# One more slot in a ring of weight loads, and the split of one weight block moved from an attention into the MLP behind it

**Trace summary.** How to read it: one execution, slowest core, us unless ns; L and a number is a source line. 1 busy time by engine, 2 the same in 40 slices (tenths; PEclk the granted TensorE clock), 3 DMA queues, 4 the chain that set the end, 5 groups by cost and what they waited for, 6 DMA issues and landing times.

```text
span 444.4 us, 8058 instructions; the slowest of 8 cores (438.8 to 444.4 us)
## 1 busy us (share of the span) xinstructions
PE 413.2 (93%) x2911; PEld 360.7 (81%) x2911; DVE 256.6 (58%) x576; ACT 228.0 (51%) x561; POOL 77.5 (17%) x127
## 2 busy tenths in 40 slices
PE   3799999999996999999999999999889989899896
PEld 2779899998995898989999889988558977666884
DVE  3566666665675565766656656555773443885321
ACT  4554554554565355544555546545673352995210
POOL 2021242231422031522314220001003001000000
PEclk9999999999997999999999999999999999999999
DMA  8998443364344053433533242898502699400200
GB/s 228 328 322 279 143 142 120 141 215 142 120 146 162 24 168 143 138 124 119 191 114 124 96 151 70 285 272 243 191 1 97 124 313 315 140 2 7 91 1 21
DMA packets 14118, 67.25 MB, mean 151 GB/s; under 512 B 1592, under 2 KB 1944, under 8 KB 7552
## 3 DMA queue, kind: packets, MB, share of 16 engines
q1 hardware_dynamic: 9634, 58.77, 40.5%
q10 hardware_dynamic: 4446, 7.97, 5.8%
HBM read 66.50 MB, written 0.23 MB: 150 GB/s over the span
## 4 chain that ended last, share of the span: by engine, by line
PE 81%; ACT 7%; DMA 5%; DVE 5%; issue 2%; SPq 0%; ACTq 0%; DVEq 0%
PE bank_proj L245 12%; PE bank_proj L247 12%; PE bank_proj L246 12%; PE bank_proj L546 6%; PE bank_o L576 5%; DMA raw<-in_block 5%; PE bank_x L245 3%; ACT ps L1000 3%; PE bank_x L246 3%; PE bank_x L247 3%; PE bank_proj L489 3%; PE bank_o L609 2%; PE bank_s L609 2%; PE bank_t L563 2%; PE bank_s L245 2%
## 5 line engine op out<-in xcount | busy, mean ns | idle before, releaser
L1094 DVE TENSOR_TENSOR piece_low<-raw,piece_high 128x512 fp32r<-128x512 f32 x100 | 70.5, 727 | 18.6 <-ACT piece_high L846 18.6
L1470 POOL TENSOR_SCALAR p<-p,rinv 112x376 f32<-112x376 f32 x32 | 39.3, 1228 | 186.5 <-DVE rinv L1187 186.5
L846 ACT CAST piece_high<-raw 128x512 fp32r<-128x512 f32 x100 | 59.0, 618 | 10.8 <-DMA raw<-in_block 10.8
L245 PE MATMUL bank_proj<-ctxT_high,piece_high 128*128 128x376 f32 (+1 forms) x144 | 50.1, 348 | 3.1 <-DVE piece_low L1094 3.1
L246 PE MATMUL bank_proj<-ctxT_low,piece_high 128*128 128x376 f32 (+1 forms) x144 | 49.7, 345 | 0.0
L247 PE MATMUL bank_proj<-ctxT_high,piece_low 128*128 128x376 f32 (+1 forms) x144 | 49.7, 345 | 0.0
L245 PE MATMUL bank_proj<-vblock_high,ctxT_high 128*126 128x512 f32 (+1 forms) x120 | 46.0, 383 | 0.0
L247 PE MATMUL bank_proj<-vblock_high,ctxT_low 128*126 128x512 f32 (+1 forms) x120 | 45.9, 383 | 0.0
L246 PE MATMUL bank_proj<-vblock_low,ctxT_high 128*126 128x512 f32 (+1 forms) x120 | 45.8, 381 | 0.0
L882 ACT ACTIVATE kT_high<-bank_proj,cols 128x375 fp32r<-128x375 f32 x32 | 18.3, 572 | 45.8 <-PE bank_proj L247 45.8
L1094 DVE TENSOR_TENSOR vblock_low<-raw,vblock_high 128x512 fp32r<-128x512 f32 x38 | 31.9, 848 | 11.5 <-ACT vblock_high L846 11.5
(11 more groups left out here) (211 smaller groups left out, 854.9 us busy)
## 6 DMA issues: line engine op xcount, KB each, us to landing
raw<-in_block SPq DMA_DIRECT2D x34, 1024.0 KB, 6.1
qraw<-in_qw ACTq DMA_DIRECT2D x29, 256.0 KB, 4.1
raw<-in_m0up SPq DMA_DIRECT2D x4, 1024.0 KB, 5.9
raw<-in_m1up SPq DMA_DIRECT2D x4, 1024.0 KB, 10.8
row<-in_rows SPq DMA_DIRECT2D x8, 224.0 KB, 15.0
raw<-in_l1q SPq DMA_DIRECT2D x1, 1024.0 KB, 7.9
raw<-in_l1kl SPq DMA_DIRECT2D x1, 1024.0 KB, 10.3
raw<-in_l1o SPq DMA_DIRECT2D x1, 1024.0 KB, 10.2
```

The costliest lines, as they stand in the source:

```text
L245: pe.matmul(out, sh, mh, start=first, stop=False)
L846: nc.scalar.copy(split_piece(u)[0], raw_piece(u)).then_inc(w_high, 1)
L1094: nc.vector.tensor_tensor(low, raw_piece(u), high, ALU.subtract).then_inc(w_split, 1)
L1470: nc.gpsimd.tensor_scalar(p[:, n % 2, 0:SKB], p[:, n % 2, 0:SKB], rinv[:, n % 2:n % 2 + 1], None, ALU.mult).then_inc(p_normed, 1)
```

**Timings so far.**

| what | value |
|---|---|
| median of three runs | 445.05 us |
| the profiled execution's own time | 446.37 us |
| its span on the slowest core | 444.4 us |
| spans of the eight cores | 438.8 to 444.4 us |
| PE busy | 413.2 us (93%) |
| DVE, ACT busy | 256.6 us (58%), 228.0 us (51%) |
| share of the chain that ended last | PE 81%, ACT 7%, DMA 5%, DVE 5% |
| loads of 1 MB, median from issue to landing | 6.1 us (blocks), 10.8 us (m1up) |
| load of m1up3 issued | 346.77 us |
| matmuls of down 0 in the second MLP begin | 350.08 us |
| matmuls of up 3 in the second MLP begin | 359.29 us |

**Reference program.**

```python
# layer 1: x is ctx_2048 (375 tokens), latents are the 112 tokens of layer 0, H = 512, 16 heads
h = jnp.concatenate([x, latents], axis=1)
q = (latents @ q_w + q_b).reshape(b, k_len, NH, DH)
kv = (h @ kv_w + kv_b).reshape(b, p + k_len, NH, DH, 2)
...
attn_out = attn_out @ out_w + out_b + residual
out = rmsnorm(attn_out, postnorm_w)
out = jax.nn.gelu(out @ mlp_w1 + mlp_b1) @ mlp_w2 + mlp_b2   # 512 -> 2048 -> 512
return out + residual
# layer 2 follows: attention with 32 query heads over the same context
```

**Modification.** The raw ring has six slots, so load i waits for the use of load i-6. To make room, two small buffers (`mask1_in` and `k2f`) are laid over the buffer `ps`. The list of pieces that layer 1's attention splits is empty, and the second MLP splits all four of its down blocks itself, on ScalarE and on VectorE.

```diff
-RAW = 5
+RAW = 6
...
-        mask1_in = late("mask1_in", [SQ, SKP], I32)
...
+        with ExitStack() as second:
+            both = lambda n, s, dt=F32: second.enter_context(nc.sbuf_tensor(n, s, dt))
+            mask1_in, k2f = both("mask1_in", [SQ, SKP], I32), both("k2f", [P, 2, SKP])
         ps = late("ps", [SQ, PSLOTS, LT])
...
-        k2f = late("k2f", [P, 2, SKP])
...
-        NEXT = {"1": block_pieces("m1down0"), "2": []}
+        NEXT = {"1": [], "2": []}
...
-                mlp(1, ACT.Gelu_apprx_tanh, "l1_m1", 1)
+                mlp(1, ACT.Gelu_apprx_tanh, "l1_m1", 0)
...
-                mlp(1, 1)
+                mlp(1, 0)
```

**Effect.** Faster: a run takes 0.97% less time than it did.

The kernel with the change takes 440.82 us (median of four runs, 440.58 to 440.92), the kernel before beside it 445.21 us (444.45 to 445.52). The ratio is 0.9903, 95% interval 0.9886 to 0.992, so 4.4 us or 1.0% faster. The profiled execution took 440.73 us. The spans of its cores are 434.9 to 438.9 us, against 438.8 to 444.4 us before.

The account below looks back on a forecast made before the run. The prediction took TensorE (93% busy) to bound the kernel, held up at two places. It summed 445.05 - 1.6 - 3.7, and a little back for waits that surface, to 440.0 us, range 438.0 to 442.8.

Parts of the forecast that it names:

- Both places: Layer 1's attention, paced by ScalarE, gain about 1.6 us; and the second MLP, held up by late m1down2, gain about 3.7 us.
- Three roundings of 0.52 us in the chain, about 1.6 us.: Layer 1's attention: three of four m1down0 pieces ScalarE rounds there stand in the chain, 0.52 us each; gain about 1.6 us.
- a little more: Layer 1's attention: unsized extra gain beyond about 1.6 us, if VectorE's subtractions also held the rounds back.
- The pieces fit under up 0, the first matmuls of the MLP, at no price.: Second MLP: four pieces take 2.18 us and fit ScalarE's 4.09 us idle before its first gelu, at no price.
- The late m1down2 stalls TensorE by 1.77 us and the clock takes 1.9 us more; gain 3.7 us.: Second MLP: six slots issue m1down2 near 346.8, not 350.35; 1.77 us stall goes, 0.94 clock should hold; gain about 3.7 us.
- surfacing waits: Whole kernel: a little of the summed gain is given back for waits that surface, reaching 440.0 us.
- The first 40 us could lose a few tenths to the earlier sixth load.: Kernel start, where DMA engines are busiest: the earlier sixth load could cost a few tenths of a us.

**Why the prediction was right, and where its sizes were off.**

The prediction was 440.0 us and the measured time is 440.82, faster as forecast. Both places gave a gain as it said, the first also through a wait between two engines that it had not booked; the terms of its sum were not of the size given.

**The main cause.** Most of the gain comes from layer 1's attention: 2.85 us on every core (35.94 to 33.09 us), from taking the four roundings and subtractions of m1down0, the first down block of layer 1's MLP, out of it. With this part alone the kernel took 442.08 us against 445.52. Of the 2.85 us, 1.59 us are the link between the two engines: with four roundings and four equal subtractions in the attention that did not wait for one another, the stage took 34.35 us and not 35.94. The other 1.25 us are the engines' own time.

**"Three roundings of 0.52 us in the chain, about 1.6 us."** This is the term that was mis-sized, 2.85 us measured. Only the 0.52 us that the chain put down to the rounding itself were booked for each round. The subtraction, 0.69 us long, stood between the rounding and VectorE's maxima, which pace the next round, so it was in series too; the prediction allowed only "a little more" for it. So the loop was paced by ScalarE and VectorE together, and not by ScalarE alone. The pieces also did not cost the same: the first two delayed the loop by 1.54 and 1.13 us, the last two almost nothing (0.15 us), although the third of them stood in the chain like the first two and was booked at 0.52 us.

**"The pieces fit under up 0, the first matmuls of the MLP, at no price."** Right. ScalarE had 4.09 us idle there before, and has 2.03 us left; the second MLP's stage is 32.9 us on every core, as it was on the cores that never stalled.

**"The late m1down2 stalls TensorE by 1.77 us and the clock takes 1.9 us more; gain 3.7 us."** The mechanism is right, and the size is near for the core it was read from: core 6 lost 3.5 us, 1.77 us of it the stall and 1.6 us in eight matmuls at half the clock. With the sixth slot alone all eight cores are at 32.9 us in this stage and the load is waited for at most about 1.3 us; without it, one core still waited 8.14 us. But it was one core of eight. Three cores (1, 3 and 4) lost nothing in the same execution: on core 3 the same load, of the MLP's third down block, came 6.6 us after its issue and ScalarE waited 5.45 us, just short enough. Only core 6 was granted half the clock in this stage. The mean of the eight stages fell by 0.95 us (33.89 to 32.94). The time is that of the slowest core, so the gain is more than that mean, and less than core 6's.

**The sum.** 1.6 and 3.7 us gave 5.3, less 0.3 us for surfacing waits, so about 5.0 us forecast; 4.4 measured. The attention gave 1.2 us more than its term, and the MLP gave less: with 2.85 us taken by the attention, about 1.5 us of the 4.4 are left for it. That share is a difference and not measured by itself: the sixth slot alone measured 2.2 us (1.7 to 3.3 by its interval), the moved split alone 3.4 us (2.1 to 4.7), and together these would be more than 4.4.

The spans of the eight cores, averaged over more executions, split the total better. The mean over the cores was 441.1 us before the change (13 executions), 439.8 us with the sixth slot alone (9), 437.8 us with the split moved alone (4) and 437.4 us with both (4). The slowest core lay above that mean by 2.7, 1.5, 2.4 and 1.5 us. So the mean core gained 3.7 us, about the attention's 2.85 us and the MLP's 0.95 us, and the sixth slot took about another 1 us from the slowest core by making the cores alike (2.7 to 1.5 us, and 2.4 to 1.5 us with the split moved). For the MLP that is about 2 us, as the sixth slot alone measured, and not 3.7.

Why the full 3.5 us of core 6 is not seen is in part shown: the slowest cores after the change were those whose second cross-attention of layer 0 took 122.0 to 122.3 us, at a granted clock of 0.93 from 130 to 200 us, where core 6 before had 121.05 us and 0.95. That is about 1 us. It is there with five slots as with six (cores 0 and 2 had it before, cores 1 and 6 with the split moved alone), so the change did not bring it; which core has it differs from one execution to the next.

**"The first 40 us could lose a few tenths to the earlier sixth load."** It did not show: the time from the start to the first residual addition is 142.2 to 144.7 us before and 141.6 to 144.3 us after. Over cores that differ by 2.5 us, a few tenths could not be told.

The Trainium skill, "Perfetto Trace Analysis", section Optimization Strategy, says that the same gap repeating on the engine that should be saturated can mean too little room for the next tile. In this case the gap that room explained was a single one: ScalarE's wait of 8.97 us in the MLP, and TensorE's stall behind it, which one more slot removed. The gaps that did repeat were VectorE's, 0.99, 0.50 and 0.51 us ahead of its first three subtractions in the attention, and room was not their cause: with the sixth slot alone they were 0.99, 0.51 and 0.51 us.

**What to carry to other kernels.**

Filler work that is split between two engines can cost far more than its instructions would unlinked (2.85 us against 1.25 us here) when its second half waits for its first and stands ahead of a loop's own work in the second engine's queue; count the link and not only the instruction, or put the filler where the second engine would wait anyway. A term read from the slowest core alone has to be looked up on the other seven before it is booked: if it is a race between a load and its user, most cores may win it already. A row of the chain names a place and not a price: of three roundings that stood in it, two held the loop up by over 1 us each and one by nearly nothing. When one more buffer slot can be had, look for the load whose issue hangs on the longest user, and see whether its wait reaches the engine that sets the pace.

**What the runs showed of the hardware.**

Four roundings of 0.61 us and four subtractions of 0.69 us, put into one loop on two engines, cost 1.11 and 0.76 us by themselves and 1.25 us together; linked, they cost 2.85 us. A stall of 1.77 us on TensorE was followed by eight matmuls at half speed on core 6, about 1.6 us, while stalls of 0.82 and 1.19 us on cores 2 and 5 were followed by none, nor was one of 0.92 us in the kernel with the split moved alone. The same load of 1 MB landed in 4.7 to 5.9 us on the eight cores when it was issued 11 us after the one before, and in 6.6 to 10.1 us when it was issued 3.6 us after another and with a third right behind it; what made it 6.6 us on one core and 10.1 us on another is not shown.
